# Y rows two taps ahead, gates of three quads read back from DRAM, and a reordered hat stage, in a two-layer metaformer kernel

### What is the reference?

```python
# block 1 of reference(), shortened
x = x + _L1_conv_ref(_ln_c(x), offset_w, offset_b, dcn_w)
#   offsets and mask from a 3x3 convolution; per tap k (nine of them):
#   py, px = base + off;  sampled = bilinear_sample(x, py, px) * mask
#   out = einsum('ckhw,ock->ohw', sampled, w)
t = _to_tokens(x)
x = _from_tokens(t + _L1_ffn_ref(_ln_t(t), Wg, bg, W1, b1, W2, b2), x)
#   top_w, top_i = top_k(x @ Wg + bg, 2);  w_dense = softmax(top_w) at top_i
#   for e in range(8):
#       h = gelu(x @ W1[e] + b1[e])
#       out = out + w_dense[:, e:e+1] * (h @ W2[e] + b2[e])
```

### Which lines change?

- Tap stage: `spread_y` runs two taps ahead and not one, `M` has three buffers, and the multiply waits for the gather of three taps back. The x rows of the first two taps are spread before the hats of the last two pairs, and copied by ScalarE before the first part of the last pair.
- Hat stage: for the first pair, ScalarE computes the first part of the hats ahead of the projection copies of units 2 and 3, and VectorE's scaling of the last quad moves between the two halves of the first pair's hats.
- Expert stage: only quad 0 spreads its gates by matmul. In quad 0, TensorE also transposes the float32 gates of the other three quads into rows (twelve transposes), VectorE copies them to `GR`, one DMA writes them to DRAM, and two DMAs for each expert broadcast a row to 64 channels each in four slots of `wbc`, which the VectorE multiply reads.

```diff
@@ -54,6 +54,7 @@
 GATES_LATE = 2
+SLOTS = 4
 NT = PAIRS * HALF
@@ -194,6 +195,9 @@
         wrep = carve([P, 2, QN])
+        wbc = IK[:, :, :, :, :].rearrange("r u i h n -> r (u i h n)")[:, 0:SLOTS * QN].rearrange("r (s n) -> r s n", s=SLOTS)
+        GR = XP[0:2 * E1, :, :, :].rearrange("r p h w -> r (p h w)")[:, 0:(QUADS - 1) * QN]\
+            .rearrange("r (q n) -> r q n", q=QUADS - 1)
         zw = carve([P, 2, QN])
@@ -221,10 +225,11 @@
         hx = Z[:, 4 * NPX:8 * NPX].rearrange("r (s i n) -> r s i n", s=2, i=2)
-        M = sq[:, :, :].rearrange("r (s i) (h n) -> r s i h n", s=2, h=HALF)
-
-        GB = Z[:, 0:NT * P // 2].bitcast(F16).rearrange("r (t n) -> r t n", t=NT)
-        GT = Z[:, NT * P // 2:NT * P].bitcast(F16)
+        M = [m.rearrange("r (i h n) -> r i h n", i=2, h=HALF) for m in
+             (sq[:, 0:2, :].rearrange("r s n -> r (s n)"), sq[:, 2:4, :].rearrange("r s n -> r (s n)"), XN[:, 0:2 * QN])]
+
+        GB = Z[:, 0:2 * P].bitcast(F16).rearrange("r (t n) -> r t n", t=4)
+        GT = Z[:, 2 * P:4 * P].bitcast(F16)
         PS = ctx.enter_context(nc.psum_tensor("PS", [P, 8, 512], F32))
@@ -234,6 +239,8 @@
         s_sel = sem("s_sel")
+        p_gr, v_gr, s_gr, s_wb = sem("p_gr"), sem("v_gr"), sem("s_gr"), [sem(f"s_wb{n}") for n in range(SLOTS)]
+        gates_out = nc.dram_tensor("gate_rows", [2 * E1, QUADS - 1, QN], F32).ap()
         g_pad = sem("g_pad")
@@ -305,7 +312,26 @@
             sp.dma_start(s16[:, :], sel16_in).then_inc(s_sel, 16)
-            for q in range(QUADS):
+            sp.wait_ge(v_gr, QUADS - 1)
+            sp.dma_start(gates_out, GR[:, :, :]).then_inc(s_gr, 16)
+            sp.wait_ge(s_gr, 16)
+
+            def gate_of(n):
+
+                if n >= SLOTS:
+                    sp.wait_ge(v_z, E1 + n - SLOTS + 3)
+                for i in range(2):
+                    row = i * E1 + n % E1
+                    sp.dma_start(wbc[i * C:(i + 1) * C, n % SLOTS, :],
+                                 gates_out[row:row + 1, n // E1, :].broadcast_to([C, QN])).then_inc(s_wb[n % SLOTS], 16)
+
+            for n in range((QUADS - 1) * E1):
+                gate_of(n)
+                if n % E1 == 4:
+                    q = n // E1
+                    sp.wait_ge(v_xm, q + 1)
+                    sp.dma_start(out_v[:, 2 * q:2 * q + 2, :], X_p[:, 2 * q:2 * q + 2, :]).then_inc(s_out, 16)
+            for q in range(QUADS - 1, QUADS):
                 sp.wait_ge(v_xm, q + 1)
@@ -730,27 +756,6 @@
             pe.wait_ge(v_id, 1)
-            def ahead(p, u):
-                if not (isinstance(p, int) and p + 2 >= PAIRS):
-                    to_pixel_rows(p + 2, u)
-                if not (isinstance(p, int) and p + 3 >= PAIRS):
-                    offsets(p + 3, 1 - u)
-                hats(p, u)
-            with pe.Fori(0, (PAIRS - 3) // 2) as b:
-                for u in range(2):
-                    ahead(b * 2 + u, u)
-            for p in range((PAIRS - 3) // 2 * 2, PAIRS):
-                ahead(p, p % 2)
-                if p + 3 >= PAIRS:
-                    fill(2, 6)
-            pe.wait_ge(s_sel, 16)
             def of_hat(ch):
@@ -768,6 +773,30 @@
                 last.then_inc(p_rx, 1)
+
+            def ahead(p, u):
+
+                if not (isinstance(p, int) and p + 2 >= PAIRS):
+                    to_pixel_rows(p + 2, u)
+                if not (isinstance(p, int) and p + 3 >= PAIRS):
+                    offsets(p + 3, 1 - u)
+                hats(p, u)
+
+            with pe.Fori(0, (PAIRS - 3) // 2) as b:
+                for u in range(2):
+                    ahead(b * 2 + u, u)
+            for p in range((PAIRS - 3) // 2 * 2, PAIRS):
+                if p == PAIRS - 2:
+                    pe.wait_ge(s_sel, 16)
+                    pe.wait_ge(a_off, PAIRS)
+                    spread_x(0)
+                    spread_x(1)
+                ahead(p, p % 2)
+                if p + 3 >= PAIRS:
+                    fill(2, 6)
+
+
+
             def spread_y(t):
@@ -780,7 +809,7 @@
             def gather(p, u, k):
-                t, s = p * K2 + k, (u + k) % 2
+                t = p * K2 + k
                 pe.wait_ge(v_M, t * 2 + 6)
@@ -788,21 +817,19 @@
                         last = mm(PS[i * C:(i + 1) * C, 7, u * NPX:(u + 1) * NPX], IK[:, u, i, h, k * C:(k + 1) * C],
-                                  M[:, s, i, h, :], start=(k == 0 and h == 0), stop=(k == K2 - 1 and h == HALF - 1))
+                                  M[k % 3][:, i, h, :], start=(k == 0 and h == 0), stop=(k == K2 - 1 and h == HALF - 1))
                 last.then_inc(p_S, 1)
-            pe.wait_ge(a_hat, 3)
-            pe.wait_ge(a_off, PAIRS)
-            spread_x(0)
-            spread_x(1)
+            pe.wait_ge(a_hat, 3 * PAIRS - 2)
+            spread_y(0)
             pe.wait_ge(a_hat, 3 * PAIRS)
-            spread_y(0)
+            spread_y(1)
             for t in range(PAIRS * K2):
                 p, u, k = t // K2, t // K2 % 2, t % K2
                 if t + 2 < PAIRS * K2:
                     spread_x(t + 2)
-                if t + 1 < PAIRS * K2:
-                    spread_y(t + 1)
+                if t + 2 < PAIRS * K2:
+                    spread_y(t + 2)
                 gather(p, u, k)
@@ -845,7 +872,7 @@
                 pe.wait_ge(a_wr, g + 1)
-                mm(bank(5), w("selg", g % E1, P)[0:C, :], quad(GT[0:C, :], g // E1), start=True, stop=True)\
+                mm(bank(5), w("selg", g % E1, P)[0:C, :], GT[0:C, :], start=True, stop=True)\
                     .then_inc(p_wr, 1)
@@ -862,11 +889,19 @@
                 pe.wait_ge(v_g, 1)
-                for half, b in enumerate((5, 7)):
-                    for t in range(half * NT // 2, (half + 1) * NT // 2):
-                        o = bank(b).bitcast(F16)[:, (t % 8) * P:(t % 8 + 1) * P]
-                        ins = nc.tensor.transpose(o, GB[:, t, :], ident16[:, :])
-                    ins.then_inc(p_gT, 1)
+                for t in range(4):
+                    ins = nc.tensor.transpose(bank(5).bitcast(F16)[:, t * P:(t + 1) * P], GB[:, t, :], ident16[:, :])
+                ins.then_inc(p_gT, 1)
+
+            def gate_rows(q):
+
+                if q > 1:
+                    pe.wait_ge(v_gr, q - 1)
+                for t in range(4):
+                    ins = nc.tensor.transpose(PS[0:2 * E1, 7, t * P:(t + 1) * P],
+                                              gw[:, 8 * q + 2 * t:8 * q + 2 * t + 2, :].rearrange("r t e -> r (t e)"),
+                                              w("ident"))
+                ins.then_inc(p_gr, 1)
             up(0, 0)
@@ -884,14 +919,16 @@
                 else:
-                    if g > GATES_LATE:
+                    if GATES_LATE < g < E1:
                         gates(g)
                     for c in range(2):
                         down(g, c)
                 if g == GATES_LATE - 1:
                     gates_by_rows()
-                    pe.wait_ge(v_gT, 2)
+                    pe.wait_ge(v_gT, 1)
                     gates(0)
+                if GATES_LATE <= g < GATES_LATE + QUADS - 1:
+                    gate_rows(g - GATES_LATE + 1)
         @block.scalar
@@ -1063,10 +1100,16 @@
                 fn(o, some, ACT.Copy).then_inc(a_ik, 1)
+            def columns(p, u, k):
+                act.wait_ge(p_rx, p * K2 + k + 1)
+                act.wait_ge(v_M, (p * K2 + k) * 2 + 2)
+                s = (u + k) % 2
+                fn(hx[:, s, :, :], PS[:, 0:2, s * NPX:(s + 1) * NPX], ACT.Copy).then_inc(a_hx, 1)
+
             def ahead(p, u):
                 first_part(p, u)
                 if none_yet(p):
-                    first_projected(range(4, UNITS))
+                    first_projected(range(2, UNITS))
                 if not (isinstance(p, int) and p + 1 >= PAIRS):
@@ -1085,20 +1128,16 @@
             offsets(1, 1)
-            first_projected(range(2, 4))
             ahead(0, 0)
             with act.Fori(0, (PAIRS - 3) // 2) as b:
                 for u in range(2):
                     ahead(b * 2 + 1 + u, 1 - u)
             for p in range((PAIRS - 3) // 2 * 2 + 1, PAIRS):
+                if p == PAIRS - 1:
+                    columns(0, 0, 0)
+                    columns(0, 0, 1)
                 ahead(p, p % 2)
             hats(PAIRS - 1)
-
-            def columns(p, u, k):
-                act.wait_ge(p_rx, p * K2 + k + 1)
-                act.wait_ge(v_M, (p * K2 + k) * 2 + 2)
-                s = (u + k) % 2
-                fn(hx[:, s, :, :], PS[:, 0:2, s * NPX:(s + 1) * NPX], ACT.Copy).then_inc(a_hx, 1)
             def taps(p0, last_pairs):
@@ -1113,8 +1152,6 @@
                             projected(p + 1, 1 - u, k, 6)
-            columns(0, 0, 0)
-            columns(0, 0, 1)
             load_table(LOG_EXP)
@@ -1148,13 +1185,13 @@
                             gates(q, 2)
-                        elif not first or e > GATES_LATE:
+                        elif first and e > GATES_LATE:
```

(43 more changed lines are left out.)

### What did one profiled run look like?

One profiled execution on the slowest core, in us unless ns is written; L12 is line 12 of the kernel. 1 busy time (PEld: TensorE's weight loads), 2 busy tenths in 40 slices (PEclk: granted clock), 3 DMA queues, 4 the chain that ended last, 5 costly groups with the idle time before them and its releaser, 6 DMA issues.

```text
span 499.2 us, 8319 instructions
## 1 busy us (share of the span) xinstructions
PE 454.9 (91%) x3044; PEld 210.2 (42%) x3044; DVE 293.2 (59%) x440; ACT 279.8 (56%) x524; POOL 20.2 (4%) x41
## 2 busy tenths in 40 slices
PE   8679899889999888779999999999989999999995
PEld 3356555344333456434444444444533333333331
DVE  3756777436555669937677767768274333333333
ACT  4615545743554447774444444443756777677773
POOL 2100100000010000300000000000000000000000
PEclk9959999989999999899999999999999999999999
DMA  8200000000000000000000000000000000000000
GB/s 312 105 2 1 0 0 0 1 0 1 1 2 1 0 1 1 1 1 1 0 2 1 1 1 1 0 1 2 1 0 0 1 21 2 21 1 0 22 0 22
DMA packets 3070, 6.67 MB, mean 13 GB/s; under 512 B 224, under 2 KB 2400, under 8 KB 2912
## 3 DMA queue, kind: packets, MB, share of 16 engines
q1 hardware_dynamic: 3040, 6.24, 3.4%
HBM read 5.20 MB, written 1.05 MB: 13 GB/s over the span
## 4 chain that ended last, share of the span: by engine, by line
PE 68%; DVE 18%; issue 6%; ACT 6%; POOL 1%; DVEq 1%; ACTq 0%; POOLq 0%
PE PS L790 12%; PE PS L843 12%; PE PS L857 11%; PE PS L686 5%; DVE sq L1443 3%; PE PS L559 3%; PE PS L616 3%; PE PS L768 3%; PE PS L465 2%; PE PS L633 2%; DVE HT L1420 2%; PE PS L386 2%; PE PS L382 2%; DVE dist L1403 2%; PE PS L778 1%
## 5 line engine op out<-in xcount | busy, mean ns | idle before, releaser
L1443 DVE TENSOR_TENSOR sq<-PS,Z 128x1024 f32<-128x1024 f32 x72 | 88.1, 1224 | 37.9 <-PE PS L778 34.5
L1140 ACT ACTIVATE arena<-PS,W 128x512 f32<-128x512 f32 x128 | 77.5, 687 | 32.9 <-PE PS L843 32.8
L790 PE MATMUL PS<-sq,IK 128*64 128x256 f32 x576 | 78.0, 391 | 5.4 <-DVE sq L1443 2.8
L1511 DVE SCALAR_TENSOR_TENSOR arena<-PS,W,arena 128x512 f32<-128x512 f32 x32 | 24.0, 750 | 73.7 <-PE PS L857 70.9
L843 PE MATMUL PS<-XN,W 64*128 64x512 f32 x256 | 64.1, 616 | 0.5 <-ACT arena L1140 0.5
L857 PE MATMUL PS<-arena,W 128*64 128x512 f32 x256 | 62.2, 605 | 0.0
L1101 ACT ACTIVATE Z<-PS 128x512 f32<-128x512 f32 x72 | 42.9, 596 | 29.8 <-PE PS L768 14.9
L790 PEld LDWEIGHTS PS<-sq,IK 128*64 128x64 f32 x576 | 35.5, 136 | 32.4 <-DVE sq L1443 15.0
L1064 ACT ACTIVATE IK<-PS 128x512 f32<-128x512 f32 (+1 forms) x40 | 22.0, 555 | 42.3 <-PE PS L686 42.3
L843 PEld LDWEIGHTS PS<-XN,W 64*128 64x128 f32 x256 | 21.9, 186 | 40.0 <-ACT arena L1140 25.0
L1353 DVE SCALAR_TENSOR_TENSOR arena<-PS,nbi,arena 128x512 f32<-128x512 f32 x32 | 22.5, 746 | 21.6 <-PE PS L616 21.6
(11 more groups left out here) (167 smaller groups left out, 608.8 us busy)
## 6 DMA issues: line engine op xcount, KB each, us to landing
W<-pack SPq DMA_DIRECT2D x1, 1568.0 KB, 12.3
X<-x SPq DMA_DIRECT2D x4, 256.0 KB, 4.1
out<-X SPq DMA_DIRECT2D x4, 256.0 KB, 2.2
W<-pack SPq DMA_DIRECT2D x1, 776.0 KB, 9.0
W<-pack SPq DMA_DIRECT2D x1, 742.0 KB, 7.5
W<-pack SPq DMA_DIRECT2D x1, 419.5 KB, 6.2
s<-sel SPq DMA_DIRECT2D x1, 352.0 KB, 12.4
W<-pack SPq DMA_DIRECT2D x1, 192.0 KB, 2.5
```

The costliest lines, as they stand in the source:

```text
L790: last = mm(PS[i * C:(i + 1) * C, 7, u * NPX:(u + 1) * NPX], IK[:, u, i, h, k * C:(k + 1) * C], M[:, s, i, h, :], start=(k == 0 and h == 0 ...
L1140: fn(H[:, n % 8, :], bank(UP_BANKS[2 * c + i]), ACT.Gelu, bias=w("mb1")[:, 2 * e + c:2 * e + c + 1])\
L1443: tt(M[:, s, :, :, :], PS[:, 2 + 2 * s:4 + 2 * s, :].rearrange("r i (h n) -> r i h n", h=HALF), bc(hx[:, s, :, :], 2, HALF), ALU.mult).the ...
L1511: stt(zw[:, g % 2, :], bank(3 + g % 2), w("mb2")[:, g:g + 1], wrep[:, g % 2, :], ALU.add, ALU.mult)\
```

### How long did it take before?

| | before |
|---|---|
| time, median of 3 | 501.89 us (501.76 to 502.85) |
| profiled execution, its own time | 500.98 us |
| its span in the trace | 499.2 us |
| TensorE matmul busy | 454.9 us (91%) |
| TensorE weight load busy | 210.2 us (42%) |
| VectorE busy | 293.2 us (59%) |
| ScalarE busy | 279.8 us (56%) |
| GpSimd busy | 20.2 us (4%) |
| chain that ended last | PE 68%, DVE 18%, issue 6%, ACT 6% |
| mean granted TensorE clock | 0.981 of full speed |

### What was predicted before the run?

It took TensorE to bound the expert stage and five of nine taps, and VectorE to pace the hat stage. Savings of 4.6 + 3.5 + 1.0 + 2.2 = 11.3 us gave 490.9 us, range 488.8 to 494.5.

### Faster or slower?

Run time went down by 0.81%.

The kernel became faster, by much less than forecast: 498.22 us, median of 20, against 501.99 (median of 20) for the kernel before in the same comparison. The ratio is 0.9919, 95% interval 0.990 to 0.9938. The forecast was 490.9 us, range 488.8 to 494.5.

The account below looks back on a forecast made before the run.

Parts of the forecast that it names:

- the term of 3.5 us for the tap stage: Tap stage: y rows two taps ahead remove waits for VectorE, 0.48 us for each of 6 pairs plus about 0.6.
- The waits of the tap stage: Tap stage: two gather waits per pair, 0.24 us each, were to go; the wait for the residual was to stay.
- the 11.3 us of the sum: Whole kernel: expected saving, 4.6 expert stage, 3.5 tap stage, 1.0 first product, 2.2 hat stage.
- Gates through DRAM: Expert stage: 24 gate matmuls save 5.1 us, twelve transposes cost 1.4, an earlier first gate saves 0.9; 4.6 us gained.
- the rival of a stage paced by DMA: Expert stage: broadcast gates pace the experts, losing 29 us against the expected time, about 520 us; chance of slower 0.03.
- the 5 us of queue for each gate: Expert stage: the rival's assumed queue time for each of 24 broadcast gates, against 3.8 us of matmuls.
- only the mask holds the second pair's masked hats: Hat stage: masked hats no longer wait behind ScalarE's projection copies, about 2.2 us gained.
- Start of the taps: Start of tap stage: x rows lie ready, y rows wait only for warming matmuls; first product about 1 us sooner.

### Why was the prediction right in direction and wrong in size?

**The main cause: x and y rows met in a group of 32 rows.** The forecast said that y rows two taps ahead take away the waits for VectorE, and it left all matmuls at their length, so that the tap stage shrinks by 3.5 us. The waits went, but the stage grew from 129.73 to 131.43 us. The rows to spread lie in the tensor `HAT`, in four groups of 32 partitions. The four y matmuls of a tap read two of these groups, and the two x matmuls ahead of them read two as well. With y one tap behind x these were four different groups. With both of the same tap one group is common to x and y in 64 of 72 taps, and in 63 of them the x matmuls stand directly ahead. There the four y matmuls span 0.49 us and not 0.39. A single y matmul didn't get longer (mean 270 ns, 273 before), so it is the start that comes later: in the common group the y matmuls come behind the x matmul. That makes 63 x 0.10 = 6.3 us at most. The tap stage lost 5.2 us by it, since one of the eight delays in nine taps fell into a wait that is there anyway: from the first gather of a pair to that of the next it took 16.64 us in the kernel before, 16.87 in the changed one and 16.17 without the meeting.

Two changes of one line show it. With only the place of the x rows changed, by one, so that x and y of the same tap use different groups, the changed kernel took 491.85 us and not 498.22, and its tap stage 126.24. In the unchanged kernel the same edit brings the meeting about and took it from 502.0 to 508.52 us. The Trainium skill, page "TensorEngine Tiling (Array Packing)", section Key Properties, says that tiles of the array work independently and may load weights and multiply in parallel. The traces agree: the y spread took 0.39 us beside x matmuls in other groups, and 0.49 where one group was common.

**The step that failed** is the term of 3.5 us for the tap stage. It counted the waits that go and put the cost of the new order at nothing: it took the time of a spread from the old rows, where the x matmuls of another tap ran beside it. In place of 3.5 us gained, the stage lost 1.70 us. The shape in the profile (32 rows) and the function that places channels (`(k - 1) % K2`) were both in view, and the change altered the distance between x and y taps, on which that placement rests.

**The waits of the tap stage were sized right.** The forecast had 0.48 us for nine taps and 3.5 us in all. Without the meeting, nine taps took 16.17 us and not 16.64, and the stage 3.49 us less (129.73 to 126.24). With the x places moved the whole kernel went from 502.02 to 491.85 us, 10.2 of the 11.3 us of the sum; that is within the range that was given for the kernel as changed.

**Gates through DRAM: right.** The forecast had 5.1 us for 24 gate matmuls (24 x 0.21 is 5.0), 1.4 us lost to twelve fp32 transposes, 0.9 us gained ahead of the first gate, 4.6 us in sum. Measured: experts 3.79 and not 4.00 us apart, transposes 3 x 0.54 = 1.6 us, and with this part alone in the old kernel the first gate came 1.08 us sooner behind the first logits and the expert stage was 4.54 us shorter. That kernel took 496.15 us against 502.0, 5.9 us less; 0.84 us of that is a shorter last store (2.56 and not 3.40 us), for which the forecast had no term. The broadcasts landed in 2.9 us, the median of 48, and paced nothing, so the rival of a stage paced by DMA, about 520 us, did not come. No run shows the 5 us of queue for each gate that it rests on.

**Why only 2.4 of these 4.6 us showed in the changed kernel.** This is the second miss. Ahead of the first gate matmul TensorE ran at 0.50 of its clock (1.2 GHz) for 6.7 us; logits that took 1.96 us took 3.18. The first gate came 17.37 us behind the first logits, and 15.23 with gates through DRAM alone, where the clock stayed at 1.00: 2.1 us. The forecast had no term for the clock. The profiled executions of three kernels in which x and y rows meet all had the low clock there: the changed kernel, the old one with the tap part alone, and the old one with the x places moved. Of five kernels without the meeting, three had 1.00 and two did not. So the meeting isn't needed for it. Over the kernels that ran four times or more, a lower clock goes with the meeting, though not strictly, and as a mean over the whole span, which holds other low stretches too. The mean granted clock was 0.978 or less in 19 of 20 of the changed kernel and in all 14 of the other two, and above 0.978 in 9 of 13 of the old kernel, in 3 of 4 with gates through DRAM alone and in 2 of 4 with the x places moved. Whether the meeting makes it more likely, and what decides it, stays open.

**Hat stage: right at its start, in part lost behind it.** The forecast said that only the mask holds the second pair's masked hats once ScalarE computes the first part ahead of two projection copies: 2.2 us. They started 2.5 us sooner, counted from the stage's start, and 2.1 us of that lasted to the last pair's distances. Only 1.4 us reached the end of the warming matmuls. ScalarE's two copies of x rows now stand ahead of the last pair's first part and cost 0.4 us. TensorE cost another 0.3: its clock was 0.50 from 211.3 to 214.6 us, the transposes of the last pair but one took 2.10 us and not 1.16, the warming matmuls behind them 2.60 and not 1.94, and the last hats' transposes started at 215.81, though ScalarE had made room at 215.33. In the kernel before the low clock fell on an earlier pair (0.52 over 207.5 to 210.5 us).

**Start of the taps: right.** The forecast had 1.0 us from x rows that lie ready. The first product started 1.49 us behind the last warming matmul before the change and 0.42 us behind it after, 1.07 us less. The hats and the start together gave 2.4 of the 3.2 us forecast, and the hats are where the rest was lost.

### What carries over to other kernels?

The time of a few small matmuls that use a part of the array's rows depends on their neighbours: before changing their order or their distance, write down which 32-row group each neighbour reads, before and after, and move the data's place along with the order. When a change takes instructions from an engine and its busy time rises, compare the busy time of each group of instructions, and not the mean of one: here the y spreads took 33.9 us in all where they had taken 28.1, at a mean of 270 and 273 ns. A change of several parts hides such a thing: gates alone gave 496.15 us, better than the whole at 498.22.

### What did the runs show of the hardware?

- Two x matmuls and four y matmuls of 256 columns in four different 32-row groups spanned 0.39 us from the first y matmul; with one group shared, 0.49. A single y matmul took 0.27 us in both. Issuing the x matmuls of 50 taps twice, in groups that y doesn't use, lengthened the tap stage by 0.3 us in all (one execution).
- The granted clock behind the tap stage fell to 0.50 for some microseconds (6.7 in the changed kernel) in some executions and stayed at 1.00 in others of nearly the same program. In 20 executions of the changed kernel the mean granted clock lay between 0.965 and 0.982, and the time between 502.47 us at 0.965 and 496.06 at 0.982.
- A broadcast of one 2 KB row from DRAM to 64 partitions landed in 2.9 us, the median of 48, and ran beside matmuls that kept their 1.87 and 1.92 us.
